# Keys' and values' last 64 channels projected as two 64-row matmuls, and units turned in 32 bits before they are split

**Trace summary.** The page is one execution under the profiler, slowest core; times in us unless marked ns, Lnnn a source line. Parts: engine busy times, 40 slices in busy tenths (PEclk is TensorE's granted clock), DMA queues, the critical chain, the costliest instruction groups (busy, mean ns, idle before and its releaser), DMA issues.

```text
span 653.3 us, 10816 instructions
## 1 busy us (share of the span) xinstructions
PE 605.5 (93%) x3471; PEld 283.7 (43%) x3472; DVE 469.3 (72%) x736; ACT 386.5 (59%) x532; POOL 178.4 (27%) x196
## 2 busy tenths in 40 slices
PE   5999999999999997999999899999899944899995
PEld 3454454333332522433442243352233423699995
DVE  1788899868888688689869589967878864233332
ACT  1477988776667376567556666637566311466652
POOL 0988997000000063020025102006202022022222
PEclk9999999999999998999999799999799965999999
DMA  8700000000000000005000001200003996333220
GB/s 223 253 2 0 2 1 2 1 17 16 17 2 18 9 8 17 2 35 181 9 16 16 0 16 76 69 0 0 0 0 105 340 326 262 105 105 102 81 87 22
DMA packets 25416, 41.54 MB, mean 64 GB/s; under 512 B 3077, under 2 KB 11494, under 8 KB 25256
## 3 DMA queue, kind: packets, MB, share of 16 engines
q1 hardware_dynamic: 21646, 34.60, 16.6%
q0 software_dynamic: 2384, 6.31, 2.7%
q10 hardware_dynamic: 1354, 0.23, 0.2%
HBM read 20.89 MB, written 18.02 MB: 60 GB/s over the span
## 4 chain that ended last, share of the span: by engine, by line
PE 86%; DVE 5%; issue 3%; ACT 2%; DMA 2%; POOL 1%; POOLq 0%; DVEq 0%; ACTq 0%; SPq 0%
PE bank L794 30%; PE pairbank L780 22%; PE bank L982 6%; PE pairbank L991 6%; PE bank L812 3%; PE pairbank L726 3%; PE pairbank L727 3%; PE bank L805 2%; PE pairbank L736 2%; PE pairbank L737 2%; PE bank L752 2%; PE bank L834 1%; ACT region L591 1%; DMA q_later<-in_ctx 1%; PE bank L825 1%
## 5 line engine op out<-in xcount | busy, mean ns | idle before, releaser
L591 ACT ACTIVATE region<-pairbank,key_bias,sim_scale 128x1024 f32<-128x1024 f32 (+1 forms) x208 | 240.6, 1200 | 137.1 <-PE pairbank L780 135.4
L1191 DVE TENSOR_TENSOR region<-region 128x1024 f32<-128x1024 f32 (+1 forms) x176 | 219.7, 1248 | 44.0 <-ACT region L591 37.7
L794 PE MATMUL bank<-region,v 128*64 128x512 f32 (+1 forms) x832 | 205.9, 616 | 0.1
L780 PE MATMUL pairbank<-q_now,kT 64*128 64x512 f16 (+1 forms) x1248 | 157.2, 383 | 8.9 <-ACT region L591 8.8
L780 PEld LDWEIGHTS pairbank<-q_now,kT 64*128 64x128 f16 (+1 forms) x1248 | 52.6, 95 | 131.0 <-ACT region L591 64.8
L794 PEld LDWEIGHTS bank<-region,v 128*64 128x64 f32 (+1 forms) x832 | 51.2, 138 | 106.0 <-issue 105.7
L496 POOL TENSOR_TENSOR st_w<-st_w,minus_half 128x4 f32<-128x4 f32 x4 | 4.1, 1033 | 222.5 <-DVE st_w L1231 222.5
L1196 DVE RECIPROCAL region<-bank 128x512 f32<-128x512 f32 x15 | 50.2, 3350 | 0.0
L515 POOL DMA_INDIRECT tokens_by_expert<-rows,slot_i x16 | 17.6, 1100 | 107.2 <-DVE rows L1294 73.0
L982 PE MATMUL bank<-region 128*128 128x128 f32 x368 | 45.0, 275 | 1.2 <-DVE region L1413 0.6
L982 PEld LDWEIGHTS bank<-region 128*128 128x128 f32 x368 | 44.5, 192 | 2.7 <-issue 1.6
(11 more groups left out here) (215 smaller groups left out, 733.1 us busy)
## 6 DMA issues: line engine op xcount, KB each, us to landing
tokens_by_expert<-empty_rows SPq DMA_DIRECT2D x8, 1285.0 KB, 16.5
region<-tokens_by_expert SPq DMA_DIRECT2D x23, 257.0 KB, 2.7
q_now<-q_later SPq DMA_DIRECT2D x12, 256.0 KB, 2.2
rows<-in_x SPq DMA_DIRECT2D x4, 512.0 KB, 9.8
w_first<-in_L_ffn_W SPq DMA_DIRECT2D x1, 2048.0 KB, 13.1
q_later<-in_L_ffn_W SPq DMA_DIRECT2D x1, 2048.0 KB, 7.4
kT<-in_L_ffn_W SPq DMA_DIRECT2D x2, 1024.0 KB, 14.7
q_later<-in_L_ffn_W SPq DMA_DIRECT2D x1, 1024.0 KB, 5.0
```

What stands on the lines that cost most here:

```text
L591: act.activation(probs[k % NP][0:r, :], pairbank[k % 2][0:r, :], ACT.Exp, bias=key_bias[0:r, kt:kt + 1], scale=sim_scale[0:r, :]).then_inc ...
L780: last = pe.matmul(pairbank[k % 2][0:r, i * QB:(i + 1) * QB], kT[channels, pair, of_key, kt * P:kt * P + r], q_now[channels, 2 * pair + of ...
L794: last = pe.matmul(bank[pair % 2][i * D:(i + 1) * D, :], v[0:r, kt, h * D:(h + 1) * D], probs[k % NP][0:r, i * QB:(i + 1) * QB], start=(kt ...
L1191: dve.tensor_tensor(acc[0:r, :], acc[0:r, :], probs[k % NP][0:r, :], ALU.add).then_inc(psum_added, 1)
```

**Timings so far.**

| what | us |
|---|---|
| median of three runs (lowest, highest) | 656.05 (654.91, 659.74) |
| the profiled execution: its time, its span | 655.23, 653.3 |
| TensorE matmul busy, VectorE, ScalarE, Pool | 605.5, 469.3, 386.5, 178.4 |
| key projections L726, L727: busy | 27.4, 26.6 |
| query projections L736, L737: busy | 16.5, 16.3 |

**Task.**

```python
xn = stable_layernorm(layernorm(x), g_norm)
q = xn @ Wq                       # 2048 x 512
k, v = split(context @ Wkv)       # 1601 x 512 each, Wkv is 192 x 1024
k, v = concat(null_k, k), concat(null_v, v)
q = q / norm(q) * q_scale         # per head
k = k / norm(k) * k_scale
out = softmax(8 * q @ k.T) @ v
x = x + tanh(g_xattn) * stable_layernorm(out @ Wo, g_out)
x = x + tanh(g_ffn) * mixture_of_8_experts(layernorm(x))
```

**Change tried.** Keys' and values' rows 128 to 191 of `Wkv` move to partitions 0 to 63 and 64 to 127 of one tile; Pool copies the last 64 context channels a second time beside themselves, so that the turned tile has them on both partition halves. Each half takes part in a matmul of 64 rows. The null key and value are added by a matmul of one row in the last key tile. A unit vector is turned in float32, two steps after its projection, and ScalarE and VectorE write the high and low half straight from PSUM; `k_scale * q_scale` is a factor of each row there (`scale_col`). Values have one PSUM place, keys three in turn. The token statistics are spread over ten steps and centring starts a step later.

```diff
+    STATS_STEPS = KT - 3
         def projection(n):
-            if n < KT:
-                return pairbank[n % 2][:, 0:INNER]
-            half = (n - KT) % 2
-            return pairbank[(n - KT) // 2 % 2][:, half * INNER:(half + 1) * INNER]
+            at = (n + 2) % 3 if n < KT else (n - KT) % 4
+            return pairbank[at // 2][:, at % 2 * INNER:(at % 2 + 1) * INNER]
+        v_projection = pairbank[1][:, INNER:2 * INNER]
...
+            def double_rest(i):                                             # Pool
+                first = CTX_PARTS[i]
+                end = CTX_PARTS[i + 1] if i + 1 < len(CTX_PARTS) else KT
+                pool.wait_ge(in_ctx[i] if first < KT - 1 else in_ctx_tail, 16)
+                pool.tensor_copy(ctx_sb[:, first:end, CC:C], ctx_sb[:, first:end, P:CC]).then_inc(ctx_doubled, 1)
...
-                if n == 1 + NT // 2:
+                if n == STATS_STEPS:
                     x_deviations()
...
+            def high_half(n):                                               # ScalarE
+                act.wait_ge(unit_turned, n + 1)
+                act.activation(turned_to(n, HIGH), turned_unit(n), ACT.Copy if n >= KT else ACT.Identity,
+                               scale=1.0 if n >= KT else scale_col[:, 0:1]).then_inc(high_kept, 1)
...
-            for s in range(NU + 4):
+            for s in range(NU + 3):
+                if s >= 3:
+                    high_half(s - 3)
                 if s < NU:
                     square(s)
-                if 2 <= s < NU + 2:
-                    high_halves(s - 2)
-                if s >= 4:
-                    keep_turned(s - 4)
-                if 0 <= s - (KT - 3) < NT:
-                    centre_x(s - (KT - 3))
+                if 0 <= s - (KT - 2) < NT:
+                    centre_x(s - (KT - 2))
...
             def project(n):                                                 # TensorE
+                if 3 <= n < KT + 3:
+                    pe.wait_ge(unit_ready, n - 2)
                 if n < KT:
-                    for half in range(2):
-                        cols = slice(half * INNER, (half + 1) * INNER)
-                        pe.matmul(pairbank[b][:, cols], chunk1T[b], wkv1[:, cols], start=True, stop=False)
-                        last = pe.matmul(pairbank[b][:, cols], chunk2T[b][0:C2 + 1, :], wkv2[0:C2 + 1, cols],
-                                         start=False, stop=True)
+                    outs = (projection(n), v_projection)
+                    for half, out in enumerate(outs):
+                        if half == 1 and n >= 1:
+                            pe.wait_ge(v_kept, n)
+                        pe.matmul(out, chunk1T[b], wkv1[:, half * INNER:(half + 1) * INNER], start=True, stop=False)
+                    for half, out in enumerate(outs):
+                        channels = slice(half * C2, (half + 1) * C2)
+                        last = pe.matmul(out, chunk2T[b][channels, :], wkv2[channels, :], start=False,
+                                         stop=(n < KT - 1))
...
+            def turn_unit(n):
+                pe.wait_ge(unit_ready, n + 1)
+                if n >= 2:
+                    pe.wait_ge(low_kept, n - 1)
+                for pair in range(PAIRS):
+                    last = pe.transpose(turned_unit(n)[:, pair, :], unit[n % 2][:, pair * P:(pair + 1) * P], ident[:, :])
+                last.then_inc(unit_turned, 1)
...
-            for s in range(NU + 4):
+            for s in range(NU + 2):
                 if s + 1 < NU:
                     turn(s + 1)
                 if s < NU:
                     project(s)
-                if s >= 4:
-                    turn_halves(s - 4)
+                if s >= 2:
+                    turn_unit(s - 2)
...
+            def low_half(n):                                                # VectorE
+                dve.wait_ge(high_kept, n + 1)
+                if n < KT:
+                    ins = dve.scalar_tensor_tensor(turned_to(n, LOW), turned_unit(n), scale_col[:, 0:1],
+                                                   turned_to(n, HIGH), ALU.mult, ALU.subtract)
+                else:
+                    ins = dve.tensor_tensor(turned_to(n, LOW), turned_unit(n), turned_to(n, HIGH), ALU.subtract)
+                ins.then_inc(low_kept, 1)
...
                 if 2 <= s < NU + 2:
                     units(s - 2)
+                if s >= 3:
+                    low_half(s - 3)
                 if s < NU:
                     sum_squares(s)
-                if 3 <= s < NU + 3:
-                    low_halves(s - 3)
-                if s - 4 >= KT:
-                    keep_turned(s - 4)
...
-                if 1 <= s < 1 + NT // 2:
-                    token_stats(2 * s - 2)
-                    token_stats(2 * s - 1)
-                if s == 1 + NT // 2:
+                if 1 <= s <= STATS_STEPS:
+                    for t in range((s - 1) * NT // STATS_STEPS, s * NT // STATS_STEPS):
+                        token_stats(t)
+                if s == STATS_STEPS:
                     token_variances()
-                if s == 3 + NT // 2:
+                if s == STATS_STEPS + 2:
                     scale_wq()
-                if s == 2 + NT // 2:
+                if s == STATS_STEPS + 1:
                     dve.wait_ge(x_rstd, 1)
```

More of the change, by code:

```diff
@@ L123, in flamingo_block @@
         wkv1 = part(2 * INNER)
-        wkv2 = part(2 * INNER)
+        wkv2 = part(INNER)
         qflat = q_later[:, :, :, :].rearrange("p a b c -> p (a b c)").bitcast(F32)
@@ L128, in flamingo_block @@
         BLOCK_COLS = H * QB // 2
-        ctx_sb = qflat[:, (NQB - 1) * BLOCK_COLS - KT * CC:(NQB - 1) * BLOCK_COLS].rearrange("p (t c) -> p t c", t=KT)
+        ctx_sb = qflat[:, (NQB - 1) * BLOCK_COLS - KT * C:(NQB - 1) * BLOCK_COLS].rearrange("p (t c) -> p t c", t=KT)
         turnedT = [part(2 * P) for _ in range(2)]
@@ L133, in flamingo_block, with turned_to @@
         x3 = [part(C) for _ in range(3)]
-        keys = [part(INNER) for _ in range(2)]
         unit = [part(INNER) for _ in range(2)]
         squares = [part(INNER) for _ in range(2)]
-        row_scale = [part(INNER).rearrange("p (h d) -> p h d", h=H) for _ in range(2)]
-        NH = 3
-        halves = [part(H * D).bitcast(F16).rearrange("p (o n) -> p o n", o=2) for _ in range(NH)]
         HIGH, LOW = 0, 1
-        def queries_of(t, half):
+        def turned_to(n, half):
+            if n < KT:
+                return kT[:, :, half, n * P:(n + 1) * P]
+            t = n - KT
             block = q_now[:, :, :] if t < TQ else q_later[:, t // TQ - 1, :, :]
@@ L173, in flamingo_block @@
         scale_qk = sb("scale_qk", [P, D])
+        scale_pair = sb("scale_pair", [P, 2 * D])
+        scale_col = sb("scale_col", [P, 1])
+        null_row = sb("null_row", [1, 2 * INNER])
+        null_place = sb("null_place", [1, P])
         scale_max = sb("scale_max", [P, 1])
@@ L236, in flamingo_block @@
         in_ctx = [sem(f"in_ctx{i}") for i in range(len(CTX_PARTS) - 1)]
-        in_ctx_tail, in_wkv1, in_wkv2, in_nullk, in_nullv = (
-            sem(n) for n in ("in_ctx_tail", "in_wkv1", "in_wkv2", "in_nullk", "in_nullv"))
+        in_ctx_tail, in_wkv1, in_wkv2k, in_wkv2v, in_nullk, in_nullv = (
+            sem(n) for n in ("in_ctx_tail", "in_wkv1", "in_wkv2k", "in_wkv2v", "in_nullk", "in_nullv"))
         in_wq, in_gnorm, in_qs, in_ks, in_mask1, in_mask2 = (
@@ L250, in flamingo_block @@
                              "wq_scaled", "wg_scaled", "wgT_kept"))
-        turned, turnT_ready, projected, squared, kv_kept, norm_ready, scale_ready, unit_ready = (
-            sem(n) for n in ("turned", "turnT_ready", "projected", "squared", "kv_kept", "norm_ready",
+        turned, turnT_ready, projected, squared, v_kept, norm_ready, scale_ready, unit_ready = (
+            sem(n) for n in ("turned", "turnT_ready", "projected", "squared", "v_kept", "norm_ready",
                              "scale_ready", "unit_ready"))
-        hi_ready, lo_ready, turned16, kept16a, kept16b = (
-            sem(n) for n in ("hi_ready", "lo_ready", "turned16", "kept16a", "kept16b"))
+        ctx_doubled = sem("ctx_doubled")
+        unit_turned, high_kept, low_kept = (sem(n) for n in ("unit_turned", "high_kept", "low_kept"))
         x_stats, x_rstd, x_factor, x3_ready = (sem(n) for n in ("x_stats", "x_rstd", "x_factor", "x3_ready"))
@@ L313, in projected_outs, with turned_unit @@
             return bank[3 - half][:, :].rearrange("p (t c) -> p t c", t=2)
-        def turned_half(half):
-            return bank[2 + half][:, 0:PAIRS * P // 2].bitcast(F16).rearrange("p (r n) -> p r n", r=PAIRS)
+        def turned_unit(n):
+            return bank[2 + n % 2][:, :].rearrange("p (r n) -> p r n", r=PAIRS)
         def projected_out(j, last=False):
@@ L332, in load_ctx @@
                 c = slice(CTX_PARTS[i], CTX_PARTS[i + 1])
-                sp.dma_start(ctx_sb[:, c, :], ctx_tiles[:, c, :]).then_inc(in_ctx[i], 16)
```

(129 more changed lines are left out.)

**After the run.** The kernel now needs 2.3% more time.

| | before | after |
|---|---|---|
| median of four runs (lowest, highest), us | 655.62 (654.91, 659.74) | 671.43 (669.1, 672.09) |
| the profiled execution: its time, its span, us | 655.23, 653.3 | 669.1, 667.3 |

The changed kernel is slower by 2.26% (ratio 1.0226, 95% interval 1.0193 to 1.026). The forecast was 664.0 us, 658.0 to 670.0.

A forecast was written before the change was run, and what follows sets the result against it. TensorE was taken to set the pace until about 107 us. The sum 656.05 - 7.7 + 1 + 4.1 + 1.5 - 0.7 + 10.5 - 1 gave about 664.0 us, range 658.0 to 670.0.

The forecast's parts named there:

- the ring: Token steps: projection, square, centring and turn in sequence, about 3.25 us against 2.46; +10.5 us over 14 steps.
- the key tiles' saving: Key steps: half-array matmuls save an estimated 0.7 us per step, 7.7 us over the first eleven.
- the tail: End of the pipeline: its shorter tail gives back 1 us.
- the stall at the first token: Before the first token's turn: token statistics end one key step later, adding about 4.1 us.
- the start and VectorE: Key stage: Pool's context doubling delays the start and VectorE, 3.2 us per step, gives some back; +1 us.
- The pair of 64-row matmuls: Key steps: two float32 half-array matmuls take 1.08 us together, where four instructions in turn need 1.72.
- the 32-bit turn of the units: Unit vectors' turns on TensorE: 32-bit turns cost what the 16-bit ones did.
- the last key tile: End of the key stage: the last key tile saves 0.7 us.
- the scaling of the query weights: After the keys: the scaling moves behind the last key's sum; +1.5 us.

**Why the prediction was right in its main mechanism and wrong in its size.**

The main cause of the loss is the ring that the later centring makes, 11.4 of the 13.3 us that the changed kernel has lost when attention starts. TensorE turns token tile s+2 ahead of projection s+1; that tile is centred by ScalarE behind the square of projection s. So square, centring, turn and projection follow one another, and a token step takes 3.33 us where it took 2.46. With the centring put ahead of the square and all else left, the stretch of query projections fell from 49.1 to 36.9 us and the kernel to 660.25 us, 0.35% above the kernel before (0.03 to 0.67%). In the old kernel that one move alone, with the centring right behind the square, gave the same 3.33 us a step, 11.2 us over 14 token steps, and 673.4 us. The forecast reckoned the ring at 3.25 us a step and 10.5 us in all; this step held, and with it the direction.

By its own terms the forecast had attention start 7.7 us later than before; measured are 13.3. Of the 5.6 us between, the key tiles' saving makes 2.0, the stretch from the first token's turn to the first query projection 2.3 (a matmul and a slow clock that were in no term), the ring 0.9 and the tail 0.8; the stall at the first token gives 0.4 back. Where it was wrong, term by term:

- **The key tiles' saving, mis-sized.** The forecast took 0.7 us a step, with 1 us in all given back by the start and VectorE: 6 us by key step 9. Measured are 4.0. The pair of 64-row matmuls does take 1.06 to 1.08 us, as foreseen, though the forecast took its 1.08 from a pair that splits the output columns and not the rows. But the 32-bit turn of the units, put at the cost of the 16-bit one, takes 0.59 us in a key step and not 0.45. So TensorE's own key step is 3.58 us and saves 0.53. And VectorE, which I had costed at its average of 3.2 us a step, has much more to do in some steps than in others: the two steps around its key biases took 8.6 us in both kernels and saved nothing, while the steps behind them saved 0.55 us each. With the 16 maximum reductions of its statistics left out, all key steps behind those went at 3.58 us and the kernel took 2.9 us less (668.51), but by the first token's turn only 1.6 us of the lead were the reductions'. An average hid the steps that bind. The Trainium skill, "TensorEngine Tiling (Array Packing)", PSUM Bottleneck, says that after a fourfold speedup of TensorE by tiling the copy out of PSUM may become the bottleneck; the trace agrees only in that VectorE became the limit of some steps: its copy of the turned input takes 0.33 us there, the statistics of one tile 0.74.
- **A matmul left out of the sum.** The null key and value, once a 65th row of the short matmuls (0.86 us, as the 128-row ones), are now 512-column matmuls of one row of their own in the last key tile: 1.92 us on the chain of waits. They were in the diff and in no term.
- **The stall at the first token.** It was foreseen (the statistics end one step later) at +4.1 us from projection 10, which is +3.4 from the square of step 9; measured are +3.0. Not foreseen is what it does to the clock: TensorE is busy for 1.3 of 6 us, then the granted clock is 0.50 for 3 us, the lower of its two levels of 1.2 and 2.4 GHz, and four instructions take 2.81 us in place of 1.72. That is 1.1 us more. The Trainium skill, "TensorE: Matmul & The Clock Gate", What's actually happening, tells that TensorE's clock has a slow and a fast level and that how busy it has been decides between them; the trace agrees. From the first token's turn to the first query projection the forecast had +0.8 (-0.7 for the last key tile, +1.5 for the scaling of the query weights behind it); measured are +3.1: the null row's 1.9, the clock's 1.1, a first turn slower by 0.25 and 0.45 for the scaling, less the 0.7 of the last key tile. The scaling was mis-sized, as the old kernel already stood 1.74 us at this place, behind the copy of the last values.
- **The ring, mis-sized a little.** Its own numbers, 14 steps of 3.25 - 2.46 us, make 11.1 and not 10.5; measured are 11.4.
- **The shorter tail.** Reckoned at -1, it was -0.2: from the last query projection on, the units' path of square, sum, power and unit vector is as long as before.

With statistics, factor, scaling and centring all a step earlier, and the new matmuls kept, the kernel took 651.97 us, 0.8% less than before (0.43 to 1.14%). So the rest of the change, with the half-array matmuls and the 32-bit turn in it, does pay here, though what each part is worth was not separated; the schedule around them took it away.

These terms explain 13.3 us, by points of time in one trace of each kernel; such points move by about 1 us from one execution to another, as the first projection took 3.02 us in the changed kernel's trace and 1.72 and 1.95 in those of two variants that do not differ there. The medians differ by 15.8 us. The changed kernel's profiled execution, at 669.1 us, is its fastest; the other three took 670.9 to 672.1 at a mean granted clock of 0.952 to 0.954, against 0.957 in the profiled one. That points to the clock in the unchanged part of the kernel, but without traces of those executions it is not shown. That such a loss occurs is shown: in the profiled execution of the old kernel with the later centring alone, the first two tiles of the experts, whose code is the same, took 12.1 us at a granted clock of 0.50, and 7.8 us at 1.00 in the kernel before.

**What to carry to other kernels.**

In a pipeline over several in-order engines, look at what a call stands behind on its engine before moving it by one step: a call that needs nothing from this step can still wait for it, and if the next step needs that call, the latencies of two engines add up to the step time. Two engines that wait for each other equally often (here 16 times each), both short of busy (23.4 and 14.2 of 30 us), are its sign in the list of waits. And cost uneven work step by step and not by its average, and every new instruction in the diff, the single-use ones too.

**What the runs showed of the hardware.**

Two float32 matmuls on opposite halves of the rows, four instructions of 512 columns, took 1.06 to 1.08 us, where four full-row ones took 1.72: 1.6 times as fast. The Trainium skill, "TensorEngine Tiling (Array Packing)", Theoretical Speedup, has up to 2 times for such a size; the trace stays short of it. A pair in the kernel before that splits the output columns took about as long (1.08 us), from which the forecast had reckoned.

A one-row float32 matmul of 512 columns costs no less than a full one: two of them took 1.92 us, two of 128 rows 1.72, both at a granted clock of 1.00.

The unchanged kernel's time goes with its mean granted clock: of 19 executions the one at 0.970 took 653.4 us, those at 0.961 took 655.3 to 657.0, and those at 0.956 and 0.957 took 658.5 to 660.3. One place where such time goes is the start of the experts: the first two of their tiles took 7.8 us at a granted clock of 1.00 in the profiled executions of the kernel before and the changed one, and 12.0 and 12.1 us at 0.50 in those of two other variants, with the same code. Differences of 1% between small sets of runs carry that with them.
